# A LayerNorm's sums moved to VectorE, four output buffers, and the loads of a second half spread out

## What was changed

In phase 1 the two ScalarE passes and three small VectorE operations of each tile become four bn_stats of 512 columns and one bn_aggr on VectorE. The wait for a free xnn buffer moves from ScalarE's first pass to VectorE's normalisation. In phase 2 there are four osl buffers, and the 14 loads of oTh[1] are issued two at a time, after each of the chunks 0 to 6, on the same queue.

```diff
             @on("scalar")
-                e.activation(out=xnn[b2][:, :], in_=xst[b][:, :], func=AF.Copy,
-                             accum_out=mv[b][:, 0:1]).then_inc(sems["ac"], 1)
...
-                e.activation(out=xnn[b2][:, :], in_=xst[b][:, :], func=AF.Square,
-                             accum_out=mv[b][:, 1:2]).then_inc(sems["ac"], 1)
...
+            @on("vector")
+                for j in range(3):
+                    e.bn_stats(st6[:, 6 * j:6 * j + 6], xst[b][:, 512 * j:512 * (j + 1)])
+                e.bn_stats(st6[:, 18:24], xst[b][:, 1536:2048]).then_inc(sems["dv"], 1)
...
+                e.bn_aggr(mv[b][:, :], st6[:, :]).then_inc(sems["dv"], 1)
...
             @on("vector")
-            def _(e, b=b, b2=b2, ac_rstd=ac_rstd):
+            def _(e, b=b, b2=b2, ac_rstd=ac_rstd, xf=xnn_free[b2]):
                 e.wait_ge(sems["ac"], ac_rstd)
+                if xf:
+                    e.wait_ge(sems[xf[0]], xf[1])
                 e.tensor_scalar(out=xnn[b2][:, :], in0=xst[b][:, :], scalar1=mv[b][:, 0:1],
...
-        osl = [ctx.enter_context(nc.sbuf_tensor(f"osl{i}", [128, W2], F32)) for i in range(2)]
+        osl = [ctx.enter_context(nc.sbuf_tensor(f"osl{i}", [128, W2], F32)) for i in range(4)]
...
-            for hh in range(H - 2):
-                dma("scalar", "oth1",
...
+        def plan_oth1_slice(hh):
+            dma("scalar", "oth1",
...
+                    ob = tt % 4
...
+            if idx < 7:
+                plan_oth1_slice(2 * idx)
+                plan_oth1_slice(2 * idx + 1)
+        oTh1_ld = cnt["oth1"]
```

More of the change, by code:

```diff
@@ L224, in plan_ln_tile, with _ @@
                        extra_waits=[xst_free[b]])
-            @on("scalar")
-            def _(e, b=b, b2=b2, xs=xs, my_x=my_x, xf=xnn_free[b2], prev=ln_prev[b]):
+            @on("vector")
+            def _(e, b=b, xs=xs, my_x=my_x, prev_aggr=ln_state["prev_aggr"]):
                 e.wait_ge(sems[xs], my_x)
-                if xf:
-                    e.wait_ge(sems[xf[0]], xf[1])
+                if prev_aggr:
+                    e.wait_ge(sems["dv"], prev_aggr)
+                for j in range(3):
+                    e.bn_stats(st6[:, 6 * j:6 * j + 6], xst[b][:, 512 * j:512 * (j + 1)])
+                e.bn_stats(st6[:, 18:24], xst[b][:, 1536:2048]).then_inc(sems["dv"], 1)
@@ L231, in _ @@
+            dv_stats = bump("dv")
+            @on("vector")
+            def _(e, b=b, dv_stats=dv_stats, prev=ln_prev[b]):
+                e.wait_ge(sems["dv"], dv_stats)
                 if prev:
                     e.wait_ge(sems["dv"], prev)
-                e.activation(out=xnn[b2][:, :], in_=xst[b][:, :], func=AF.Copy,
-                             accum_out=mv[b][:, 0:1]).then_inc(sems["ac"], 1)
-            ac_copy = bump("ac")
+                e.bn_aggr(mv[b][:, :], st6[:, :]).then_inc(sems["dv"], 1)
@@ L237, in _ @@
+            dv_aggr = bump("dv")
+            ln_state["prev_aggr"] = dv_aggr
             @on("scalar")
-            def _(e, b=b, b2=b2, ac_copy=ac_copy):
-                e.wait_ge(sems["ac"], ac_copy)
-                e.activation(out=xnn[b2][:, :], in_=xst[b][:, :], func=AF.Square,
-                             accum_out=mv[b][:, 1:2]).then_inc(sems["ac"], 1)
[L242 to L271, removed]
+            def _(e, b=b, dv_aggr=dv_aggr, prev=ln_prev[b]):
+                e.wait_ge(sems["dv"], dv_aggr)
+                if prev:
+                    e.wait_ge(sems["dv"], prev)
+                e.activation(out=rstd[b][:, :], in_=mv[b][:, 1:2], func=AF.Ln,
@@ L884, in build_nc @@
         xsl_used_dv = [0, 0]
-        osl_st = [0, 0]
+        osl_st = [0, 0, 0, 0]
         chunks = [(half, ec) for half in range(2 if do_ph2 else 0) for ec in range(NEC)]
@@ L929, in build_nc @@
                     extra_waits=(ph2_finals if hh < 4 else []))
-            for hh in range(H - 2):
-                dma("scalar", "oth1",
[L932 to L936, removed]
-        oTh0_ld = [cnt[s] for s in OTH0]
-        oTh1_ld = cnt["oth1"]
+        oTh0_ld = [cnt[s] for s in OTH0]
+        oTh1_ld = 0
+        def plan_oth1_slice(hh):
+            dma("scalar", "oth1",
+                (lambda hh=hh: (
+                    bass.AP(oTh[1], hh * 1024, [[H * 1024, 128], [1, 1024]]),
+                    bass.AP(outT_d.tensor, hh * 128 * S + 1024, [[S, 128], [1, 1024]]),
+                    False)),
+                extra_waits=(ph2_finals if hh == 0 else []))
         for idx in range(len(chunks)):
@@ L1000, in build_nc, with _ @@
                     dv_out1 = bump("dv")
+                    ob = tt % 4
                     @on("vector")
-                    def _(e, pp=pp, tb=tb, ec=ec, xsp=xsp, syp=syp, pe_out=pe_out,
-                          xsl_ld=xsl_ld, osl_gate=osl_st[tb], dv_out1=dv_out1,
+                    def _(e, pp=pp, tb=tb, ob=ob, ec=ec, xsp=xsp, syp=syp, pe_out=pe_out,
+                          xsl_ld=xsl_ld, osl_gate=osl_st[ob], dv_out1=dv_out1,
                           bac=bb_state["biasbc_ac"]):
@@ L1010, in _ @@
                             e.wait_ge(sems[syp], osl_gate)
-                        e.tensor_tensor(out=osl[tb][:, :], in0=pp[:, 0:W2], in1=xsl[tb][:, :],
+                        e.tensor_tensor(out=osl[ob][:, :], in0=pp[:, 0:W2], in1=xsl[tb][:, :],
                                         op=ALU.add).then_inc(sems["dv"], 1)
                         e.wait_ge(sems["dv"], dv_out1)
-                        e.tensor_tensor(out=osl[tb][:, :], in0=osl[tb][:, :],
+                        e.tensor_tensor(out=osl[ob][:, :], in0=osl[ob][:, :],
                                         in1=biasbc[:, ec * W2:(ec + 1) * W2],
@@ L1019, in build_nc @@
                     xsl_used_dv[tb] = dv_out
-                    osl_st[tb] = dma("scalar", syp,
-                                     (lambda tt=tt, tb=tb, ec=ec: (
+                    osl_st[ob] = dma("scalar", syp,
+                                     (lambda tt=tt, ob=ob, ec=ec: (
                                          bass.AP(y_d.tensor, tt * 128 * E + ec * W2, [[E, 128], [1, W2]]),
-                                         osl[tb][:, :], False)),
+                                         osl[ob][:, :], False)),
                                      extra_waits=[("dv", dv_out)])
+            if idx < 7:
+                plan_oth1_slice(2 * idx)
+                plan_oth1_slice(2 * idx + 1)
+        oTh1_ld = cnt["oth1"]
         sy_final = [cnt["sy0"], cnt["sy1"]]
```

## The computation

```python
xn = _layernorm(x, axis=-1)
x = x + _L0_attn_ref(xn, wq, wk, wv, wo) + _L0_ffn_ref(xn, weight, bias)
# attention: q, k, v = xn @ w*; rope(q), rope(k); 16 heads of 128, causal softmax; out @ wo
# ffn: scale = mean(|weight|); w_t = clip(round(weight / scale), -1, 1); xn @ (w_t * scale).T + bias
```

## Baseline

| what | value |
|---|---|
| time, median of 2 runs | 1983.97 us (1967.95 to 1999.99) |
| profiled execution, its time / its span | 1947.29 us / 1945.7 us |
| spans of the 8 cores | 1904.0 to 1945.7 us |
| TensorE busy | 1542.5 us (79%) |
| VectorE busy | 725.1 us (37%) |
| ScalarE busy | 540.4 us (28%) |
| DMA loads of xsl, median to landing | 3.3 us |
| DMA stores y<-osl, median to landing | 3.8 us |
| DMA loads of wtc / woc, median to landing | 14.2 / 14.6 us |
| on the chain that ended last: DMA y<-osl | 9% |
| on that chain: DMA oTh<-outT_scr | 3% |

### Profiler output for the unedited kernel

The page is one execution under the profiler, slowest core; times in us unless marked ns, Lnnn a source line. Parts: engine busy times, 40 slices in busy tenths (PEclk is TensorE's granted clock), DMA queues, the critical chain, the costliest instruction groups (busy, mean ns, idle before and its releaser), DMA issues. The chain is left out here.

```text
span 1945.7 us, 29646 instructions; the slowest of 8 cores (1904.0 to 1945.7 us)
## 1 busy us (share of the span) xinstructions
PE 1542.5 (79%) x9096; PEld 887.5 (46%) x9096; DVE 725.1 (37%) x1527; ACT 540.4 (28%) x901; POOL 102.2 (5%) x117
## 2 busy tenths in 40 slices
PE   0405339999999899999999999997367989898998
PEld 0202113444444344444444444443256777787777
DVE  0313233335445456546645744643011212121212
ACT  3222144563554353344335245244000000000000
POOL 1100001011000100000000000000000000000000
PEclk9957669999999999999999999999678999999999
DMA  9993545067154675467357345001845565747472
GB/s 167 142 125 60 81 70 103 28 114 130 57 118 66 131 119 91 90 105 108 83 92 128 72 65 84 18 9 31 197 100 123 117 139 105 145 115 147 109 148 76
DMA packets 350390, 194.93 MB, mean 100 GB/s; under 512 B 240163, under 2 KB 338468, under 8 KB 343844
## 3 DMA queue, kind: packets, MB, share of 16 engines
q0 software_dynamic: 139040, 92.29, 29.2%
q1 hardware_dynamic: 157732, 63.53, 18.0%
q10 hardware_dynamic: 53472, 37.23, 6.8%
HBM read 177.28 MB, written 32.51 MB: 108 GB/s over the span
## 5 line engine op out<-in xcount | busy, mean ns | idle before, releaser
L624 ACT ACTIVATE et<-pC,bias 128x512 bf16<-128x512 f32 (+3 forms) x240 | 149.9, 625 | 609.1 <-PE pC L611 608.6
L518 PE MATMUL pA<-xnT,wslk 128*128 128x512 bf16 x480 | 118.4, 403 | 188.7 <-DMA xnT<-xnn 188.5
L661 PE MATMUL pF<-et,onms 128*128 128x512 bf16 (+3 forms) x640 | 222.1, 349 | 16.4 <-ACT et L624 12.3
L974 PE MATMUL pA<-wtc,xnT 128*128 128x256 bf16 x1024 | 139.9, 297 | 96.1 <-DVE osl L1014 85.0
L974 PEld LDWEIGHTS pA<-wtc,xnT 128*128 128x128 bf16 x1024 | 107.2, 106 | 119.1 <-issue 100.0
L518 PEld LDWEIGHTS pA<-xnT,wslk 128*128 128x128 bf16 x480 | 47.4, 103 | 248.6 <-issue 203.7
L635 DVE TENSOR_TENSOR et<-et,trim 128x128 bf16<-128x128 bf16 x256 | 57.2, 225 | 267.7 <-ACT et L624 264.1
L1011 DVE TENSOR_TENSOR osl<-pA,xsl 128x256 f32<-128x256 f32 x64 | 27.2, 425 | 338.8 <-PE pA L990 188.0
L663 PE MATMUL pG<-et,vh 128*128 128x512 bf16 (+3 forms) x384 | 135.4, 356 | 0.0
L624 ACT ACTIVATE et<-pD,bias 128x512 bf16<-128x512 f32 (+3 forms) x208 | 130.8, 629 | 1.0 <-PE pD L611 0.6
L990 PE MATMUL pA<-woc,oTh 128*128 128x256 bf16 x896 | 115.8, 284 | 17.8 <-DMA oTh<-outT_scr 17.8
(11 more groups left out here) (102 smaller groups left out, 1891.9 us busy)
## 6 DMA issues: line engine op xcount, KB each, us to landing
xst<-wf POOLq DMA_DIRECT2D x32, 1024.0 KB, 7.3
xst<-x POOLq DMA_DIRECT2D x16, 1024.0 KB, 17.0
xsl<-x SPq DMA_DIRECT2D x128, 128.0 KB, 3.3
wtc<-wtT_scr ACTq DMA_DIRECT2D x16, 1024.0 KB, 14.2
woc<-wo POOLq DMA_DIRECT2D x16, 1024.0 KB, 14.6
y<-osl ACTq DMA_DIRECT2D x128, 128.0 KB, 3.8
wslq<-wq POOLq DMA_DIRECT2D x16, 512.0 KB, 8.1
wslk<-wk POOLq DMA_DIRECT2D x16, 512.0 KB, 10.7
```

Source lines behind the costliest of these rows:

```text
L518: e.matmul(pp[:, 0:CW], wsl[:, it * 128:(it + 1) * 128], bass.AP(xnT, it * S + c * CW, [[NT * S, 128], [1, CW]]), start=(it == 0), stop=False)
L624: e.activation(out=et[slot][:, col0:CW], in_=pc_[:, col0:CW], func=AF.Exp, scale=INV_SQRT_D, bias=bias3[:, :]).then_inc(sems["ac"], 1)
L661: e.matmul(pF[:, col0:CW], onm[:, :], et[slot][:, col0:CW], start=(kt == 0), stop=(kt == nkt - 1))
L974: e.matmul(pp[:, 0:W2], bass.AP(xnT, it * S + tt * 128, [[NT * S, 128], [1, 128]]), wtc[ecb][:, it * W2:(it + 1) * W2], start=(it == 0), s ...
```

## Measured

Faster: a run takes 5.7% less time than it did.

The changed kernel takes 1844.16 us (median of 11 runs) against 1965.32 us before (median of 10). These medians hold disturbed runs; the ratio of the undisturbed runs is 0.943 (95% interval 0.9389 to 0.947), that is about -111 us on a time near 1953 us (the undisturbed runs after, 1842 us, over 0.943). The fastest runs are 1840.93 and 1946.82 us.

A forecast was written before the change was run, and what follows sets the result against it. The prediction took phase 2 to be held by TensorE's waits for additions into two osl buffers. Its terms, -30, -42, -10 and +6 us, sum to about -76 us from a base between 1947 and 1968: 1885 us, range 1840 to 1930.

The forecast's parts named there:

- both stalls come from two output buffers: Phase 2: TensorE's 85.0 us of waits for additions into osl, 28.4 at the start and 56.6 later, come from two osl buffers.
- the store is late because it stands behind the wtc load: Phase 2 boundaries: each chunk's first store of y stands behind the wtc load and takes 12.58 us; two tiles last 7 us.
- The start: Start of phase 2: 28.4 us of idle time and some 3 us of matmuls at the low clock go, -30 us.
- The first seven boundaries: Phase 2: two serial oTh loads, 3 to 8 us each, ahead of wtc and stores eat most of the gain: -10 us.
- The last boundaries: Phase 2, last eight boundaries, without oTh loads: each loses a 4.1 us stall and a slow restart, about -42 us in all.
- The LayerNorm: Phase 1: TensorE waits for DMA transposes, so ScalarE's saved passes buy nothing; VectorE's sums before each group cost +6 us.
- The way to a slower time: Phase 2: each oTh pair takes 23.77 us, seven boundaries lengthen by some 17 us each (+119), about 2015 us; slower: chance 0.03.

## Afterwards

### Why the prediction was right in its cause and short by 40 us

The prediction was 1885 us with a range of 1840 to 1930; the time is 1844 us, at the low edge. Of the some 40 us between them about 8 are the base, taken at 1961 us where the kernel before takes about 1953 us; the rest, about 35 us, is gain that was not forecast (111 us where 76 were). The main cause of the outcome: TensorE stood still because VectorE's additions into osl, which free the psum banks, waited for late stores of y. TensorE lost 85.0 us of idle time to this on the slowest core before and 3.5 us after. Four buffers alone gave a ratio of 0.962, spreading the oTh[1] loads alone 0.997, both together 0.945, the whole change 0.943.

Phase 2 can be cut into stretches at four points: the start of its first tile, and of the fifth tile of chunks 0, 7 and 14 (1363.7, 1428.1, 1668.5 and 1900.2 us on the slowest core before). Each of the two later stretches holds seven boundaries, and the first seven are those with a pair of oTh[1] loads. Slowest core, then mean core:

| stretch | slowest, before | slowest, after | mean, before / after |
|---|---|---|---|
| start, to the fifth tile | 64.4 us | 37.3 us | 64.6 / 39.6 us |
| first seven boundaries | 240.5 us | 200.2 us | 237.4 / 198.3 us |
| last seven boundaries | 231.6 us | 195.6 us | 232.8 / 196.8 us |

- **That both stalls come from two output buffers: right for the boundaries, not for the start.** The boundary stalls vanished with four buffers alone (25.5 us of stalls left, 23.8 of them at the start). The start's stall lost only 4.6 of its 28.4 us by that, and went with the oTh[1] loads spread and still two buffers. The prediction named those loads as what the stores stood behind; they were the cause there.
- **That the store is late because it stands behind the wtc load: right.** With the wtc loads moved to the GpSimd queue, and still two buffers, the boundary stalls fell to 1.7 us, the longest store from 13.8 to 8.8 us, and the ratio was 0.967. What was not foreseen is that part of the lateness was the store's issue, held for 5.64 of its 12.58 us.
- **The start, forecast at -30 us: right.** The stretch fell by 27.1 us, and the fifth tile's matmuls, at the low clock, had taken 6.54 us (3.57 + 2.97) where two runs take 3.50: 3.0 us more, -30.1 in all. It needs the spread: with four buffers alone 23.8 us of that wait stay, since the fourteen serial loads keep the queue until about 1426 us.
- **The first seven boundaries, forecast at -10 us: this is the term that was mis-sized.** They gave -37.3 us (240.5 - 200.2, less the 3.0 that belong to the start). The loads in pairs do stand ahead of the stores, and do delay them: a store landed 15.5 us after its additions. The prediction took the two loads as serial, 3 to 8 us each; but only the first one's landing holds the queue (6.92 us), as the second is merely issued before wtc and the store. And the prediction named the room, 14 us of four tiles and about 3 us of the spare psum bank, and then did not hold the delayed store against it: 15.5 us fits in 17 us. TensorE waited 0.49 us there. With three buffers and all else of the change, so 3.5 us less room, such delays cost 15.1 us of stalls and the time rose to 1865 us; so the delay is real, and four buffers cover it with next to nothing to spare.
- **The last boundaries, forecast at 6 us each, -42 us in all: nearly right**, -36.0 us, 5.1 us each. The text spoke of eight; there are 14 weight loads after the first two chunks, seven of them without a pair, and 42 us is the sum for seven.
- **The LayerNorm, forecast at +6 us: right that nothing is gained, and the +6 not seen.** The sums on VectorE alone gave 1.0003 (0.9972 to 1.0035), -5 to +7 us. The groups wait for the DMA transposes, 173.0 us of TensorE's first 330 with the new sums. The mean core does start phase 2 later, by 12.2 us there and by 5.7 us in the whole change against the change without this part (1346.8 - 1341.1); the slowest core does not (1363.9 against 1363.7 us), and the slowest core is the metric.
- **The way to a slower time did not come about.** It priced a pair at 23.77 us, from the one load that met the first weight loads of phase 2; a pair held the queue for 8.1 us in the changed kernel, of which the store waited about 5 us, and for 10.4 us with two buffers.

The sum of terms as measured on the slowest core is -30 at the start, -37 at the first seven boundaries, -36 at the last seven and nothing for the LayerNorm: -103 us, as the profiled spans say. The timed runs say about -111 us (0.9389 to 0.947 is -104 to -119 us); no trace shows where the further 8 us lie, if they are more than scatter. The forecast was -76. That the time still fell inside the range is owed to the range's width: its lower edge, 1840 us, lies 4 us under the time.

### What to carry to other kernels

Size a ring of output buffers by the longest time a store takes to land where large loads are due, its wait for its turn to be issued included, and not by its median: here the median was 3.8 us, the stores that stalled TensorE took 11 to 14 us, 15.5 us passed where other loads were ahead, and two tiles of room were 7 us. Look at what stands ahead of a small store in its queue, and at the length of the issuing instruction: moving the large load to another queue bought most of what two more buffers did (ratios 0.967 and 0.962). Spreading other loads into the same queue cleared the start's stall, but paid only once the buffers had room for the delay at the boundaries: it was worth -25.4 us of phase 2 with four buffers and nothing with two. Taking work off an engine that waits for a transfer gained nothing here.

### What the runs showed that was not expected

- The length of a stall did not by itself say whether TensorE came back at the low clock. With three buffers, TensorE restarted at the full rate after 1.79 us of idle time, 16 matmuls in 1.91 us, and at the low one after 2.31 us, in 3.53 us; the mean granted clock of the 4 us around the second is 0.57, mostly the level of 1.2 GHz, around the first 1.00, that of 2.4 GHz. But in the kernel before a restart after 3.82 us of idle time was at the full rate too, with a granted clock of 1.00 around it:

```profile
1489.92 1.91 PE L956 MATMUL pB<-wtc,xnT 128*128 128x256 bf16 x16 [1.79 <-DVE osl L998]
```

```profile
1582.20 3.53 PE L956 MATMUL pB<-wtc,xnT 128*128 128x256 bf16 x16 [2.31 <-DVE osl L998]
```

```profile
1702.13 1.91 PE L974 MATMUL pA<-wtc,xnT 128*128 128x256 bf16 x16 [3.82 <-DVE osl L1014]
```

The granted clock around the first two, then around the third:

```profile
1489.00:1493.00 4.00, 3.08 (x29) 2.80 (x30) 1.43 (x4) 0.00 (x0) 0.00 (x0) 1.00 0.27 80
...
1582.00:1586.00 4.00, 3.80 (x20) 2.73 (x21) 0.82 (x3) 0.00 (x0) 0.00 (x0) 0.57 0.28 80
```

```profile
1700.00:1704.00 4.00, 1.87 (x18) 1.71 (x19) 1.61 (x4) 0.00 (x0) 0.00 (x0) 1.00 0.22 71
```

(The columns are the stretch, its length, busy us of the five engines, granted clock, DMA share and GB/s.) On the slowest core before, 12 of the 14 restarts, after 2.76 to 5.79 us of idle time, were partly or wholly at the low clock and cost about 1.5 to 2.2 us beyond the stall itself (as 3.35 against 1.75 us); two, after 3.82 and 3.45 us, cost 0.2 us.

- The cores come closer together with the sums on VectorE: phase 2 starts between 1318.4 and 1370.3 us over the cores before, and between 1340.3 and 1363.9 us with that part alone. The cores that were early are late, and the latest is no later. TensorE's waits for the transposes came closer together as well, from 138.5 to 190.1 us over the cores before to 157.7 to 173.0 us. Why was not tried; the 12.2 us that the mean core lost this way cost nothing only because the slowest core sets the time.
